# Summing the quadratic products of a group on DVE ahead of PE's product with ones, in a cross-attention kernel

## The chip, the core and the metric

The kernel runs on one core of a Trainium2 chip. The metric is device time in microseconds (us), the median of several executions. PE is the matrix engine (PEld its weight loads), DVE the vector engine, ACT the scalar engine, POOL the general engine, SP the engine that issues the DMA transfers. PE's granted clock has two levels here, 2.4 GHz (written 1.00) and 1.2 GHz (0.50).

## What is computed

Two layers of cross attention over 32 batches of 112 query rows (320 features, 20 heads of 16) and 375 context tokens of 512 features. The change touches layer 0 only, and in it the norm of a mean of the tokens:

```python
probs_t = softmax(q @ k_t * attn_scale)                # per head, over 371 text tokens
text_out = probs_t @ v_t
qsem = einsum('bhst,bte->bhse', probs_t, text_ehs)     # mean of the context tokens
qsem = qsem / max(norm(qsem), EPS)
sem = einsum('bhse,bne->bhsn', qsem, l2norm(ip_ehs))
probs_ip = softmax(q @ k_ip * attn_scale + 0.5 * sem) * spatial_mask
out = (text_out + probs_ip @ v_ip) @ W_out + b_out + x
```

Layer 1 attends to four segments of the same context with its own weights and adds its four outputs.

## The kernel before

The norm of qsem is not computed from qsem. With the Gram matrix G of a batch's context (G = ctx ctx^T, kept as a high part Gh and a low part Gl, only blocks on one side of the diagonal, doubled off it), the squared norm is a quadratic form of the unnormalized probabilities: the sum over tokens of prob x (G prob). The 371 tokens lie in three chunks of 125, 125 and 121 partitions. The heads go in five groups of four; one group's tile is 125 x (4 x 112) columns for each chunk.

For each group n of layer 0: **st0.n** computes the scores of three chunks on PE into `scores`, and ACT writes two exponentials of each chunk (`prob_hi` and `prob`, L816 and L818). **quad0.n.c** is the product of G with prob_hi for chunk c: 2, 4 or 6 matmuls on PE (L654) into a work bank; DVE makes 2 prob - prob_hi (L993) and multiplies it by the bank (L998) into `quad[:, n % 2, c, :]`. **pvz0.n** sums over tokens on PE into `heads_out`: prob with the values (L664, 12 matmuls), then the three chunks of quad with `quad_one`, a tile that has a one in column 21 (L670, another 12), each chunk after it has been written. ACT copies heads_out to `oT`, **on0.n** transposes it back, ACT copies that to `o0`. **root.0** (heads 0 to 15) and **root.1** (16 to 19) prepare the squared norm on DVE (L1004 to L1010), and POOL raises it to the power -0.5 (L441). **sem** (L1017 to L1028) makes the small softmax on DVE with one exponential on ACT. **pipT, ipo, attT0, out0, xT1, q1** take the result through PE, DVE and ACT in turn to layer 1's queries.

The steps run in one list, `ORDER`, for every engine: each engine walks through it and issues its own part of a step, in order. A prime marks a step for the next batch: **cT.c'** transposes a context chunk (ACT copies ctx_hi, DVE forms ctx_lo), **k0, v0, G, kT0** are the next batch's keys, values, Gram matrix and transposed keys. v1 and k1 are layer 1's values and keys, kT1 its transposed keys, nat a pass over the scores for the maximum, qAT and qBT transposed queries. An engine that waits holds back everything behind it in its own list.

PE writes most steps into three work banks in rotation (`WORK_BANKS`, `WorkBanks`): a step waits until the step three places before it in the list of bank steps has been emptied by its engine (`FREED_BY`). `banks.emptied(...)` is the semaphore wait that a given step's bank has been emptied. G reads ctx_hi and ctx_lo of all chunks; in the old order it comes behind k0.0', which waits for cT.2'.

Of the kernel before, what the change touches and what calls it, by code (L numbers as in the profile page):

```python
# [22 lines left out]
ALU = mybir.AluOpType  # L23
# [31 lines left out]


ORDER = [
# [10 lines left out]
]  # L68

CONTEXT = ("cT", "k0", "v0", "G", "kT0")  # L70
# [137 lines left out]
def cross_attention(nc, ins, out):  # L208
    with ExitStack() as ctx:
# [3 lines left out]
        def sem(name):  # L213
            return ctx.enter_context(nc.semaphore(name))
# [101 lines left out]
        kh0_done, kh1_done = Signal(sem("kh0_done"), NC), Signal(sem("kh1_done"), NC + 1)  # L316
        kA0_done, kA1_done = Signal(sem("kA0_done"), NG), Signal(sem("kA1_done"), NG)
        Gh_done = Signal(sem("Gh_done"), 2)
        kip_done = Signal(sem("kip_done"), 1)
        sq_sum, root_done = Signal(sem("sq_sum"), 2), Signal(sem("root_done"), 2)  # L320
        shift_done, e_done = Signal(sem("shift_done"), 1), Signal(sem("e_done"), 1)
# [160 lines left out]
        def _(pe):  # L482
# [34 lines left out]
            def context(where, b, step):  # L517

                stem, n, part, mark = parse(step)

                def same(other):

                    return other + mark

                if (stem, n) == ("cT", 0):
                    pe.wait_ge(ctx_in.sem, ctx_in.at(b, 16))
                if (stem, n) == ("kT0", 0):
                    pe.wait_ge(kip_in.sem, kip_in.at(b, 16))
                    pe.wait_ge(*banks.emptied(where, b, same("k0.2")))
                if (stem, n) == ("k0", 0):  # L530
                    pe.wait_ge(*banks.emptied(where, b, same("cT.2")))
                w = work_bank(where, b, step)
                if stem == "cT":
                    mm = transposes(w, [ctx_nat[:, n, e * P:(e + 1) * P] for e in range(EC)])
                elif stem in ("k0", "v0"):
                    mm = projection(w[0:TC, 0:C], slice(n * TC, (n + 1) * TC), slice(0, C), stem)
                elif (stem, n) == ("G", 0):
                    mm = projection(w[0:TC, 0:TP], slice(0, TC), slice(0, TP))
                elif (stem, n) == ("G", 1):
                    projection(w[0:TC, 0:T - TC], slice(TC, 2 * TC), slice(TC, T))  # L540
                    mm = projection(w[0:TC, T - TC:2 * (T - TC)], slice(2 * TC, T), slice(TC, T))
                elif stem == "kT0":
                    mm = transposes(w, [flat(khl[:, c, :, :, :], n) for c in range(NC)])
                mm.then_inc(work_full, 1)
# [17 lines left out]
            def attention(where, b, step):  # L562
# [85 lines left out]
                elif stem == "ipsc":  # L648
                    for g in range(NG):
                        mm = product(w[0:S, g * HG * NIP:(g + 1) * HG * NIP],  # L650
                                     [(qT[0][k][:, g, :], kip[k][:, g, :, :].rearrange("p h n -> p (h n)")) for k in range(2)])
                elif stem == "quad0":
                    rows = ROWS0[part]
                    mm = product(w[0:rows, 0:GW], [(G[0:ROWS0[j], j, part * TC:part * TC + rows], prob_hi[0:ROWS0[j], n % 2, j, :])  # L654
                                                   for j in range(part + 1) for G in (Gh, Gl)])
                elif stem == "pvz0":

                    if n >= 1:
                        pe.wait_ge(oT_done[0].sem, oT_done[0].at(b, n))
                    pe.wait_ge(prob_done.sem, prob_done.at(b, (n + 1) * NC))  # L660
                    for c in range(NC):
                        rows = ROWS0[c]
                        for j in range(HG):
                            nc.tensor.matmul(heads_out[j * HROWS:(j + 1) * HROWS, :], V0_flat[0:rows, c, value_columns(0, n * HG + j)],  # L664
                                             prob[0:rows, n % 2, c, j * S:(j + 1) * S], start=(c == 0), stop=False)
                    for c in range(NC):
                        rows = ROWS0[c]
                        pe.wait_ge(*banks.emptied(where, b, same(f"quad0.{n}.{c}")))
                        for j in range(HG):
                            mm = nc.tensor.matmul(heads_out[j * HROWS:(j + 1) * HROWS, :], quad_one[0:rows, :],  # L670
                                                  quad[0:rows, n % 2, c, j * S:(j + 1) * S], start=False, stop=(c == NC - 1))
                    mm.then_inc(heads_full.sem, 1)
                elif stem == "pv1":
                    buf = (NG + n) % 2
                    if n == 0:
                        pe.wait_ge(vobj_in.sem, vobj_in.at(b, 32))
                    if n >= 1 and part == 0:
                        pe.wait_ge(oT_done[1].sem, oT_done[1].at(b, n))
                    for c in range(NC) if part == 0 else ():
                        pe.wait_ge(prob_done.sem, prob_done.at(b, NG * NC + n * NC + c + 1))  # L680
                        for j in range(HG):
                            nc.tensor.matmul(sets_out[j * HROWS:(j + 1) * HROWS, 0, :], V1_flat[:, c, value_columns(1, n * HG + j)],  # L682
                                             prob[:, buf, c, j * S:(j + 1) * S], start=(c == 0), stop=(c == NC - 1))
                    for k, V, width in ((1, V1to[:].rearrange("p h t d -> p (h t d)"), 2 * D), (2, V1x, D)) if part == 1 else ():
                        for j in range(HG):
                            mm = nc.tensor.matmul(sets_out[j * HROWS:(j + 1) * HROWS, k, :],  # L686
                                                  V[:, (n * HG + j) * width:(n * HG + j) * width + HROWS],
                                                  prob[:, buf, 0, j * S:(j + 1) * S], start=True, stop=True)
                    if part == 1:
                        mm.then_inc(heads_full.sem, 1)  # L690
                elif stem == "on0":
                    mm = transposes(w, [oT[:, g % 2, 0, :] for g in natural_groups(n)])
                elif stem == "on1":

                    for k in range(3):
                        mm = nc.tensor.transpose(w[0:S, k * P:(k + 1) * P], oT[:, (NG + n) % 2, k, :], ident[:])  # L696
                elif stem == "pipT":
                    mm = transposes(w, [small["pip"][:].rearrange("p h n -> p (h n)")])
                elif stem == "ipo":
                    mm = product(w[0:S, 0:C], [(pipT[:], v_bd[:].rearrange("p h d -> p (h d)"))])  # L700
                elif stem in ("attT0", "attT1"):
                    mm = transposes(w, [att[layer][:, c0:c0 + rows] for c0, rows in KC])
                elif stem in ("out0", "out1"):
                    mm = product(w[0:S, 0:C], [(attT[:, k, :], wc[f"o{layer}"][:, k, :]) for k in range(len(KC))])
# [154 lines left out]
        def _(dve):  # L859
# [93 lines left out]
            def attention(where, b, step):  # L953
# [33 lines left out]
                elif stem == "quad0":  # L987

                    rows, k = ROWS0[part], n * NC + part
                    if n >= 2 and part == 0:  # L990
# [6 lines left out]
                    dve.wait_ge(two_done.sem, two_done.at(b, k + 1))  # L997
                    v.tensor_tensor(quad[0:rows, n % 2, part, :], w[0:rows, 0:GW], quad[0:rows, n % 2, part, :],  # L998
                                    ALU.mult).then_inc(freed_dve, 1)
                elif stem == "root":  # L1000

                    lo, hi = ROOT_HEADS[n]
# [101 lines left out]
```

## Time and profile before

| | us |
|---|---|
| median of 3 runs | 3056.27 (3056.21 to 3057.2) |
| profiled execution, its own time | 3058.5 |
| its span, first to last instruction | 3056.6 |
| PE busy | 2883.1 (94%) |
| PE weight loads busy | 2404.9 (79%) |
| DVE busy | 1942.4 (64%) |
| ACT busy | 1426.7 (47%) |
| POOL busy | 224.1 (7%) |

The mean granted clock is 0.99; it is below 1.00 only at the start and in the last batch. One batch takes about 92.3 us, and the order repeats in 31 of them; the last runs without the primed steps. Busy time of PE counts pipelined matmuls whose ends are modelled, so that a wait seen between starts is a little longer than the idle time printed for it.

### The profile page before, as it was taken

How to read it: one execution, taken by the hardware profiler on the slowest of the kernel's cores; microseconds unless marked ns; L12 is line 12 of the kernel's file. 1: busy time of each engine (PE TensorE's matmuls, PEld its weight loads, DVE VectorE, ACT ScalarE, POOL GpSimd, SP SyncE). 2: the span in 40 equal slices, each digit the busy share in tenths (PEclk: the TensorE clock that was granted, in tenths of full speed). 3: DMA queues.
4: the chain of work that ended last, by engine and by line, in shares of the span. 5: the costliest groups of instructions: out<-in, count | busy, mean ns of one | idle time of the engine just before them, and what ended most of it. 6: DMA issues, size and time to landing. Idle time of an engine off the chain costs nothing.

```text
span 3056.6 us, 83842 instructions
## 1 busy us (share of the span) xinstructions
PE 2883.1 (94%) x35748; PEld 2404.9 (79%) x35748; DVE 1942.4 (64%) x4334; ACT 1426.7 (47%) x3601; POOL 224.1 (7%) x169
## 2 busy tenths in 40 slices
PE   4999999999999999999999999999999999999997
PEld 3787778887788787788887878887878877888875
DVE  3666666666666666666666666666666666666664
ACT  2454444544454554454544444554444444545442
POOL 3000000000000000000000000000000000000000
PEclk8999999999999999999999999999999999999997
DMA  5000000000000000000000000000000000000000
GB/s 171 14 17 18 6 14 17 18 18 17 4 15 17 18 18 17 2 17 17 18 17 16 4 17 18 17 18 10 9 17 18 17 17 5 14 17 18 18 5 3
DMA packets 36942, 55.76 MB, mean 18 GB/s; under 512 B 5536, under 2 KB 23424, under 8 KB 36576
## 3 DMA queue, kind: packets, MB, share of 16 engines
q1 hardware_dynamic: 36576, 50.40, 5.2%
q8 instruction: 288, 4.72, 0.6%
q14 instruction: 78, 0.64, 0.1%
HBM read 44.33 MB, written 6.06 MB: 16 GB/s over the span
## 4 chain that ended last, share of the span: by engine, by line
PE 87%; DVE 5%; ACT 4%; issue 2%; SPq 1%; DMA 0%; DVEq 0%; ACTq 0%
PE work L486 54%; PE work L500 8%; PE scores L645 8%; PE heads_out L682 4%; PE heads_out L664 4%; PE scores L632 3%; PE heads_out L670 3%; DVE qB L981 2%; PE heads_out L686 2%; PE work L696 2%; ACT V L728 1%; DVE ctx_lo L904 1%; DVE Gl L904 1%; ACT Gh L728 1%; ACT ctx_hi L728 1%
## 5 line engine op out<-in xcount | busy, mean ns | idle before, releaser
L981 DVE TENSOR_REDUCE qB<-scores 112x4 fp32r<-112x16 f32 (+3 forms) x800 | 577.6, 774 | 98.9 <-PE scores L632 98.7
L818 ACT ACTIVATE prob<-scores 125x448 f32<-125x448 f32 (+1 forms) x960 | 497.5, 555 | 34.7 <-PE scores L645 31.3
L998 DVE TENSOR_TENSOR quad<-work,quad 125x448 f32<-125x448 f32 (+1 forms) x480 | 300.0, 625 | 190.9 <-PE work L486 161.0
L486 PE MATMUL work<-prob_hi,Gh 125*125 125x448 f32 (+1 forms) x960 | 370.3, 386 | 0.0
L486 PE MATMUL work<-prob_hi,Gl 125*125 125x448 f32 (+1 forms) x960 | 351.5, 366 | 0.0
L993 DVE SCALAR_TENSOR_TENSOR quad<-prob,prob_hi 125x448 f32<-125x448 f32 (+1 forms) x480 | 296.0, 617 | 28.8 <-ACT prob L818 28.8
L816 ACT ACTIVATE prob_hi<-scores 125x448 fp32r<-125x448 f32 (+1 forms) x480 | 267.9, 558 | 94.7 <-PE scores L645 94.7
L441 POOL TENSOR_TENSOR t_f<-t_sq,minus_half 112x16 f32<-112x16 f32 x64 | 124.2, 1957 | 2469.4 <-DVE t_sq L1006 2469.4
L728 ACT ACTIVATE khl<-work 125x320 fp32r<-125x320 f32 (+3 forms) x224 | 97.9, 437 | 404.0 <-PE work L486 404.0
L645 PE MATMUL scores<-qTA,kA 32*125 32x112 f32 (+1 forms) x3840 | 245.5, 284 | 1.7 <-ACT prob L818 1.6
L645 PEld LDWEIGHTS scores<-qTA,kA 32*125 32x125 f32 (+1 forms) x3840 | 186.3, 184 | 70.1 <-issue 57.5
L728 ACT ACTIVATE oT<-heads_out 128x112 f32<-128x112 f32 (+1 forms) x320 | 116.0, 362 | 259.2 <-PE heads_out L670 222.8
L645 PE MATMUL scores<-qTB,kB 32*125 32x112 f32 (+1 forms) x3840 | 230.2, 269 | 0.0
L486 PEld LDWEIGHTS work<-prob_hi,Gh 125*125 125x125 f32 (+1 forms) x960 | 177.7, 185 | 23.0
L486 PEld LDWEIGHTS work<-prob_hi,Gl 125*125 125x125 f32 (+1 forms) x960 | 177.3, 185 | 15.2
L645 PEld LDWEIGHTS scores<-qTB,kB 32*125 32x125 f32 (+1 forms) x3840 | 187.7, 185 | 0.0
L904 DVE SCALAR_TENSOR_TENSOR khl<-work,khl 125x320 fp32r<-125x320 f32 (+3 forms) x224 | 109.5, 489 | 119.7 <-ACT khl L728 119.6
L632 PE MATMUL scores<-kA,qTA 32*112 32x376 f32 x1280 | 138.5, 420 | 33.1 <-DVE qB L981 30.2
L500 PE MATMUL work<-ident,khl 125*128 125x125 f32 x960 | 150.5, 276 | 13.5 <-DVE V L929 13.3
L934 DVE SCALAR_TENSOR_TENSOR kB<-work,is_hi,row_of 128x375 fp32r<-128x375 f32 x160 | 91.6, 605 | 97.1 <-ACT kA L728 96.9
L975 DVE SCALAR_TENSOR_TENSOR kB<-work,is_hi,seg_rows 128x375 fp32r<-128x375 f32 x160 | 94.4, 607 | 86.4 <-ACT kA L728 85.3
L728 ACT ACTIVATE V<-work 125x320 f32<-125x320 f32 (+1 forms) x160 | 72.3, 452 | 160.7 <-PE work L486 160.7
(195 smaller groups left out, 6631.8 us busy)
## 6 DMA issues: line engine op xcount, KB each, us to landing
ctx_nat<-in_ctx SPq DMA_DIRECT2D x32, 750.0 KB
x_nat<-in_x SPq DMA_DIRECT2D x32, 140.0 KB, 8.5
out<-y_out SPq DMA_DIRECT2D x32, 140.0 KB, 2.0
v_bd<-sp_v_dram SPq DMA_DIRECT2D x32, 100.0 KB
khl<-sp_k_dram SPq DMA_DIRECT2D x96, 10.0 KB
sp_k_dram<-sp_k SPq DMA_DIRECT2D x3, 320.0 KB, 5.5
sp_nat<-in_ctx SPq DMA_DIRECT2D x12, 64.0 KB, 2.2
w_kip<-in_L_xattn_W_k_ip SPq DMA_DIRECT2D x1, 640.0 KB, 4.3
```

The costliest lines, as they stand in the source:

```text
L441: return nc.gpsimd.tensor_tensor(dst, src, minus_half[:].to_broadcast(src.shape), ALU.pow)
L486: mm = nc.tensor.matmul(dst, lhsT, rhs, start=(n == 0), stop=(n == len(pairs) - 1))
L500: mm = nc.tensor.transpose(dst[0:cols, col:col + rows], src, ident[0:rows, 0:rows])
L632: mm = nc.tensor.matmul(scores[0:S, j, 0:TP], qT[layer][0][mine, n, :], kA[layer][mine, n, :], start=True, stop=True)
L645: mm = nc.tensor.matmul(scores[0:rows, j, c * S:(c + 1) * S], keys[layer][mine, n, c * TC:c * TC + rows], qT[layer][half][mine, n, :], sta ...
L728: return nc.scalar.activation(dst, src, ACT.Copy, scale=scale)
L816: nc.scalar.activation(prob_hi[0:rows, buf, c, :].rearrange("p (h s) -> p h s", h=HG), src, ACT.Exp)\
L818: nc.scalar.activation(prob[0:rows, buf, c, :].rearrange("p (h s) -> p h s", h=HG), src, ACT.Exp)\
L904: return v.scalar_tensor_tensor(out=dst, in0=src, scalar=scale, in1=hi.bitcast(F32), op0=ALU.mult, op1=ALU.subtract)
L981: last = v.tensor_reduce(qB[:, n * HG:(n + 1) * HG, 1, s:s + 1], scores[0:S, 0:HG, t0:t1], AX_X, ALU.max, negate=True)
L993: v.scalar_tensor_tensor(out=quad[0:rows, n % 2, part, :], in0=prob[0:rows, n % 2, part, :], scalar=2.0, in1=prob_hi[0:rows, n % 2, part, ...
L998: v.tensor_tensor(quad[0:rows, n % 2, part, :], w[0:rows, 0:GW], quad[0:rows, n % 2, part, :], ALU.mult).then_inc(freed_dve, 1)
```

## The change

The two adds of each group are done by DVE: behind the product of chunk 1 and of chunk 2, quad of that chunk is added to quad of chunk 0, in place. Each add waits for the product just before it (its `emptied` semaphore, which DVE itself raises), and the second one for the first. PE's pvz0 then waits for both adds (`zadd_done`) and multiplies only chunk 0 with quad_one: 4 matmuls in place of 12.

The order is another one. Of what stands near the quads: v1.1, v1.0txt and v1.0ip are now between them in place of v1.2; cT.0' and cT.1' come before pvz0.4; between sem and pipT stand cT.2' and G.0' (before: v1.0ip, v1.0txt and kT1.3); the kT1 steps lie later, between pipT and xT1; v0.0' moves behind nat1.0, kT0.0' ahead of G.1', q0' ahead of st1.1. v0.0' and G.0' get the wait for cT.2' that k0.0' has.

```diff
-    "st0.0", "v1.2", "quad0.0.0", "quad0.0.1", "st0.1", "quad0.0.2", "quad0.1.0", "pvz0.0", "st0.2", "quad0.1.1",
...
+    "st0.0", "v1.1", "quad0.0.0", "quad0.0.1", "st0.1", "quad0.0.2", "quad0.1.0", "quad0.1.1", "pvz0.0", "st0.2",
+    "quad0.1.2", "quad0.2.0", "v1.0txt", "quad0.2.1", "pvz0.1", "st0.3", "quad0.2.2", "on0.1", "quad0.3.0", "quad0.3.1",
+    "pvz0.2", "st0.4", "on0.2", "quad0.3.2", "quad0.4.0", "pvz0.3", "quad0.4.1", "on0.3", "quad0.4.2", "v1.0ip", "root.0",
+    "cT.0'", "cT.1'", "pvz0.4", "ipsc", "on0.4", "root.1", "kT1.0", "v1.2", "sem", "cT.2'", "G.0'", "pipT", "ipo", "kT1.1",
+    "attT0", "kT1.2", "out0", "kT1.3", "kT1.4", "xT1", "q1", "k0.0'", "qAT1.0", "qAT1.1", "nat1.0", "v0.0'", "nat1.1",
+    "v0.1'", "xT0'", "nat1.2", "k0.1'", "nat1.3", "k0.2'", "nat1.4", "qBT1.0", "kT0.0'", "G.1'", "qBT1.1", "st1.0", "q0'",
+    "st1.1", "pv1.0.0", "pv1.0.1", "qAT0.0'", "kT0.1'", "kT0.2'", "st1.2", "pv1.1.0", "pv1.1.1", "kT0.3'", "on1.0", "st1.3",
...
+        zadd_done = Signal(sem("zadd_done"), NG * (NC - 1))
...
-                if (stem, n) == ("k0", 0):
+                if (stem, n) in (("k0", 0), ("v0", 0), ("G", 0)):
                     pe.wait_ge(*banks.emptied(where, b, same("cT.2")))
...
-                    for c in range(NC):
-                        rows = ROWS0[c]
-                        pe.wait_ge(*banks.emptied(where, b, same(f"quad0.{n}.{c}")))
-                        for j in range(HG):
-                            mm = nc.tensor.matmul(heads_out[j * HROWS:(j + 1) * HROWS, :], quad_one[0:rows, :],
-                                                  quad[0:rows, n % 2, c, j * S:(j + 1) * S], start=False, stop=(c == NC - 1))
+                    pe.wait_ge(zadd_done.sem, zadd_done.at(b, (n + 1) * (NC - 1)))
+                    for j in range(HG):
+                        mm = nc.tensor.matmul(heads_out[j * HROWS:(j + 1) * HROWS, :], quad_one[:],
+                                              quad[:, n % 2, 0, j * S:(j + 1) * S], start=False, stop=True)
...
                     v.tensor_tensor(quad[0:rows, n % 2, part, :], w[0:rows, 0:GW], quad[0:rows, n % 2, part, :],
                                     ALU.mult).then_inc(freed_dve, 1)
+                    if part >= 1:
+
+                        dve.wait_ge(*banks.emptied(where, b, step))
+                        if part >= 2:
+                            dve.wait_ge(zadd_done.sem, zadd_done.at(b, n * (NC - 1) + part - 1))
+                        v.tensor_tensor(quad[0:rows, n % 2, 0, :], quad[0:rows, n % 2, 0, :], quad[0:rows, n % 2, part, :],
+                                        ALU.add).then_inc(zadd_done.sem, 1)
```

## Rows read from the trace of the kernel before

**Rows 1.** The page, part 4: the chain that ended last, by engine

```profile
PE 87%; DVE 5%; ACT 4%; issue 2%; SPq 1%; DMA 0%; DVEq 0%; ACTq 0%
```

**Rows 2.** Stretches of one batch: length, busy PE, PEld, DVE, ACT, POOL; PEclk, DMA, GB/s

```profile
1579.68:1606.00 26.32, 26.32 (x441) 22.24 (x441) 17.94 (x31) 16.42 (x41) 0.00 (x0) 1.00 0.12 41
...
1579.68:1671.99 92.31, 88.91 (x1120) 74.30 (x1119) 59.92 (x134) 44.14 (x113) 6.27 (x5) 1.00 0.05 15
```

**Rows 3.** Timeline, PE's weight loads: start, length, operation, [idle before it and releaser]

```profile
1608.84 0.17 PEld L486 LDWEIGHTS work<-kipA,qTA 128*112 128x112 f32 x1 [0.39 <-ACT V L728]
1614.66 0.27 PEld L486 LDWEIGHTS work<-v_bd,pipT 80*112 80x112 f32 x2 [0.81 <-issue]
1616.04 0.27 PEld L500 LDWEIGHTS work<-ident,part 112*128 112x128 f32 x3 [1.10 <-DVE part L1032]
1619.65 0.27 PEld L500 LDWEIGHTS work<-ident,x 112*128 112x128 f32 x3 [0.39 <-DVE x L1036]
1621.03 1.35 PEld L486 LDWEIGHTS work<-w_q,xT 128*112 128x112 f32 x6 [0.68 <-ACT xT L728]
...
1629.27 0.21 PEld L632 LDWEIGHTS scores<-kA,qTA 32*112 32x112 f32 x4 [0.40 <-issue]
...
1632.14 0.21 PEld L632 LDWEIGHTS scores<-kA,qTA 32*112 32x112 f32 x4 [0.72 <-issue]
...
1642.99 0.63 PEld L500 LDWEIGHTS work<-ident,khl 125*128 125x128 f32 x6 [0.63 <-DVE V L929]
```

**Rows 4.** The chain that ended last in order of time: start, us on it

```profile
1586.98 0.58 PE heads_out L670 x24
```

**Rows 5.** Timeline of DVE in the quad stage of that batch

```profile
1582.88 0.62 DVE L998 TENSOR_TENSOR quad<-work,quad 125x448 f32<-125x448 f32 x1 [0.71 <-PE work L486]
1583.42 0.61 DVE L993 SCALAR_TENSOR_TENSOR quad<-prob,prob_hi 125x448 f32<-125x448 f32 x1
1584.13 0.62 DVE L998 TENSOR_TENSOR quad<-work,quad 125x448 f32<-125x448 f32 x1
...
1604.33 0.62 DVE L998 TENSOR_TENSOR quad<-work,quad 121x448 f32<-121x448 f32 x1 [0.30 <-PE work L486]
```

**Rows 6.** Instructions of tile part: count, ns min/median/max

```profile
L1048 DVE TENSOR_TENSOR part<-part x32: 477/479/493, 185.3 to 3047.2; 112x320 f32<-112x320 f32 x32
```

**Rows 7.** Timeline of all engines behind the quad stage of that batch

```profile
1606.18 0.19 DVE L1004 SCALAR_TENSOR_TENSOR t_least<-o 112x16 f32<-112x16 f32 x1 [1.23 <-ACT o L728]
...
1606.67 3.88 POOL L441 TENSOR_TENSOR t_f<-t_sq,minus_half 112x16 f32<-112x16 f32 x2 [77.79 <-DVE t_sq L1006]
...
1608.87 0.23 PE L486 MATMUL work<-kipA,qTA 128*112 128x16 f32 x1 [0.19 <-ACT V L728]
...
1609.85 0.39 PE L486 MATMUL work<-w_v1ip_hi,ctx_hi 128*125 128x320 f32 x1
...
1610.58 0.76 DVE L1017 TENSOR_TENSOR s_sem<-s_gip,t_f 112x80 f32<-112x80 f32 x1 [0.31 <-POOL t_f L441]
...
1611.69 0.31 PE L486 MATMUL work<-w_v1txt_hi,ctx_hi 128*77 128x320 f32 x1
...
1613.38 0.30 DVE L1028 SCALAR_TENSOR_TENSOR s_pip<-s_e,smask,t_rs 112x80 f32<-112x80 f32 x1
...
1621.32 0.68 DVE L904 SCALAR_TENSOR_TENSOR ctx_lo<-work,ctx_hi 128x500 fp32r<-128x500 f32 x1 [0.40 <-ACT ctx_hi L728]
```

**Rows 8.** The page, part 6: DMA issues, KB each, us to landing

```profile
x_nat<-in_x SPq DMA_DIRECT2D x32, 140.0 KB, 8.5
```

**Rows 9.** First and last batch: a wait in PE's timeline, then stretches as in rows 2

```profile
97.26 0.43 PE L632 MATMUL scores<-kA,qTA 32*112 32x376 f32 x4 [1.91 <-DVE qB L981]
...
98.00:99.00 1.00, 1.00 (x9) 1.00 (x8) 1.00 (x1) 0.55 (x1) 0.00 (x0) 0.81 0.00 0
...
102.00:103.00 1.00, 1.00 (x20) 0.94 (x17) 0.09 (x1) 0.54 (x2) 0.00 (x0) 0.99 0.30 35
...
3035.00:3040.00 5.00, 5.00 (x87) 4.22 (x87) 0.88 (x5) 2.24 (x5) 0.00 (x0) 0.50 0.00 0
```

12 rows, old and new, of the table ORDER are left out of this document.

## The prediction

> **What bounds the kernel now.** I read the chain of work that ended last first: PE has 87% of it [rows 1], so the span is PE's queue from end to end. Then the busy time by stretches for one batch in the middle (1579.68 to 1671.99, 92.31 us from one st0.0 to the next): PE is busy 88.91 of it, and all of the 26.32 us from st0.0 to the end of pvz0.4, at a granted clock of 1.00; DVE has 17.94 us of work there [rows 2]. So in that stage PE sets the pace and DVE waits for it. The timeline of PE's weight loads, cut to the rows with idle time, shows where PE waits in the rest of the batch: ipsc 0.39, ipo 0.81, attT0 1.10, xT1 0.39, q1 0.68, two nat1 steps 0.40 and 0.72, kT0.1' 0.63, together 5.1 us from start to start [rows 3]. Four of the eight belong to the chain sem, pipT, ipo, attT0, out0, xT1, q1, in which DVE, ACT and PE take turns.
>
> Below, t is the time since st0.0 of a batch began (1579.68 in [rows 2]).
>
> **Removed on PE.** The product with quad_one takes 0.58 us a group for three chunks [rows 4]. One chunk stays, so 2/3 of 0.58, 0.39 us, goes; five groups give 1.93 us a batch. All of it is on the path today.
>
> **Added on DVE: ten adds a batch.** The trace has no such add. Bounds: a sum of two SBUF tiles of 320 columns took 479 ns [rows 6], the two-input instruction of 448 columns from SBUF 0.61 [rows 5]. I take 0.61, since columns and operands are the same. The wait in front counts as well: where an instruction waits for the one just before it, the starts are 0.72 us apart (1583.42 to 1584.13), otherwise 0.54 (1582.88 to 1583.42) [rows 5]. Part 0 costs 0.72 + 0.54 = 1.26 us as now; parts 1 and 2 cost 0.72 + 0.72 + 0.54 = 1.98 each, because the add waits for the product. A group is 5.22 us of DVE against 3.78 now. The first product starts where it does now, at t = 3.2 (1582.88), as quad0.0.0 stands behind one v1 step in both orders. From there DVE has 5 x 5.22 - 0.72 = 25.4 us without a hole and is free for root.0 at t = 28.6. Behind each waiting add stand the next group's instructions in DVE's queue; PE waits for those by way of the banks, and pvz0 by way of zadd_done.
>
> **PE in the same stage.** It does five st0 (0.8 each), fifteen quad0 (2.45 a group), five shorter pvz0 (0.9), and now three v1 steps (1.84 each, 1609.85 to 1611.69 [rows 7]), three on0 and two cT' in place of one v1 and two on0. That fills the stage up to about t = 28: less than DVE's 28.6. So DVE becomes the bound here, by little. Followed step by step, quad0.3.1 waits some 0.4 us for the bank that quad0.2.2 frees on DVE, and pvz0.3 some 0.7 us for its second add: 1.1 us of waits (0.7 to 1.5) where there are none now.
>
> **The sem chain and G.0'.** From the start of root.0 on DVE (1606.18) over two POOL powers (3.88 us), the start of sem (1610.58) to the end of s_pip (1613.38 + 0.30) it takes 7.50 us [rows 7]. Nothing in it is changed. With root.0 at t = 28.6 it ends at t = 36.1. Until now three v1 steps and the kT1 steps cover it. The new order leaves PE, after pvz0.4 (which ends at t = 29.7), ipsc 0.98, on0.4 0.1, kT1.0 0.3, v1.2 1.84 and cT.2' 0.4, with the change-overs between them 3.7: it is through at t = 33.4. Next stands G.0', with its new wait: it needs ctx_lo of all three chunks. The third, cT.2', stands behind sem in DVE's queue (and its copy behind sem's exponential in ACT's), so its lo part of 0.68 us [rows 7] begins at t = 36.0, as s_pip drains, and G.0' at about 36.8. PE waits 3.4 us (2.2 to 4.0). Queued behind it are pipT, ipo and so all of the chain to q1, and at the other engines everything that these feed. v0.0', with the same new wait, comes long after and waits for nothing.
>
> **The rest of the batch.** The chain from pipT to q1 keeps its 3.0 us of waits [rows 3]: G.0' has moved ahead of it, and the kT1 steps now lie between its links in place of cT'. The 0.39 before ipsc goes (v1.0ip was copied long before), and so does the 0.63 before kT0.1', which now has q0' and two steps of layer 1 ahead of it. In the nat1 stage 1.1 become about 1.5 (1 to 2): v0.0' no longer covers the copy of qAT1.0 ahead of nat1.0. For the later part I allow 0.2. The two loads that SP issues on the steps moved (khl after kT1.4, x after q0') come no closer to their users than now; ctx_nat is the first load of a round (line 407), and x_nat, issued behind it, lands 8.5 us after its issue [rows 8], far ahead of cT.0' at t = 28. So I put the loads at nothing; if ctx_nat were late, cT.0' would hold pvz0.4 back for as long.
>
> **Sum without the clock.** Waits: 1.1 + 3.4 + 3.0 + 1.5 + 0.2 = 9.2 in place of 5.1, that is +4.1; work -1.9; net +2.2 us a batch (1.2 to 3.0). The last batch has no steps of a next one but the same later sem chain, so I count it alike: 32 x 2.2 = 70 us.
>
> **The clock.** A wait of 3.4 us is longer than any in the steady batches. What such a wait does is in the first batch: PE waited 1.91 us before nat0.4 (97.26), the granted clock went from 1.00 to 0.50 at about 98.6 and came back at 102.0, with PE busy throughout [rows 9]. So 3.4 us ran at 1.2 in place of 2.4 GHz, 1.7 us of work lost. The steady batches, with no single wait over 1.10, stay at 1.00 [rows 2, 3]. The new wait lies beyond the one that was followed by a fall. Bounds a batch: 0, and the price of a fall that outlasts G.0' (below); I take 1.7, the row's, in the 31 batches of the loop: 53 us. The page "TensorE: Matmul & The Clock Gate" of the Trainium skill, section "HAM oscillation — how this bites in real kernels", describes a loop in which each pass's wait for data halves the clock, so that the price comes anew each time. By it every batch pays, as taken here; by the rows of the steady batches alone none would, and the sum would end 53 us lower.
>
> **Total.** The profiled execution took 3058.5 us (span 3056.6 and 1.9 around it), 2.2 above the median of the runs, 3056.27. 3058.5 + 70 + 53 = 3181.5; less 2.2, 3179 on the scale of the median; I say 3180.
>
> **Rivals.**
> 1. *The clock holds.* The wait is there, but the dense work on both sides keeps the clock up. For it: 31 batches with waits adding up to 3 us in the chain don't lower it. Against it: the fall in [rows 9]. Time: 3126 (3095 to 3150).
> 2. *The clock stays low.* After a fall, G.0' is followed by short steps with waits between, not by dense work as in the first batch. In the last batch the clock was 0.50 from 3035 to 3040 although PE was busy all 5.00 us [rows 9]. Then G.0', out0, q1 and k0.0' run at half speed: two of 12 products (1.84 each [rows 7]) and two that I estimate at 1.4, 6.5 us a batch at the most in place of 1.7: up to 3330. A mix of both kinds of fall is what my upper end stands for.
> 3. *Faster: the sem chain is covered after all.* If ctx_lo of the third chunk is there when cT.2' is through on PE, the 3.4 us wait is gone, no fall follows, and 2.2 - 3.4 = -1.2 us a batch remains: 3018. The sum turns where the chain from root.0 to s_pip and ctx_lo ends 2.2 us earlier than worked out, at t = 34.6 in place of 36.8: DVE would have to be done with the ten adds 2.2 us earlier, 0.22 us less for each add with its wait; 0.34 less gives the whole 3018. For it: the chain's POOL part depends on when root.0 starts, not on PE. Against: the order of instructions in DVE's queue, and the durations in [rows 5], which hardly vary.
>
> **How the numbers follow.** The forecast, wait and short falls, has a chance of 0.50; rival 1 0.30; rival 2 0.08; rival 3 0.09; 0.03 that gains and waits cancel. The likeliest gives 3180. The range must reach to rival 1 with its lower end of 1.2 us a batch, 3095, and up to falls that on average cost 4.4 us a batch: 3180 + 31 x 2.7 = 3264, so 3095 to 3265; rival 3 and the long falls stay outside. About 0.2% (6 us) is what a measurement of this kernel can tell from no change: slower 0.88, same 0.03, faster 0.09.
>
> **What would show it.** PE: a group's last product of one chunk at 0.2 us. DVE: about 1.44 us more a group, no idle time between the products of a batch, busy share up by some 200 us. PE's waits: one of about 3 us a batch before G.0', released by ctx_lo on DVE, and small ones before quad0 and pvz0. Granted clock: dips below 1.00 behind that wait. Wrong if the wait before G.0' is under 2 us, if DVE idles in the quad stage, or if the clock stays at 1.00 and the time still lies above 3150.

## The result and the profile after

| | before | after |
|---|---|---|
| median, us | 3056.73 (4 runs) | 3201.74 (4 runs, 3200.2 to 3203.81) |
| ratio to before | 1 | 1.0474, 95% interval 1.0456 to 1.0492 |
| span of the profiled execution | 3056.6 | 3199.8 |
| mean granted clock | 0.990 | 0.961 |

The change makes the kernel 4.7% slower, some 145 us. The page of the changed kernel, busy time of each engine and then the chain that ended last, by engine (before: [rows 1] and the table of the profile):

```profile
PE 2918.9 (91%) x33188; PEld 2399.6 (75%) x33188; DVE 2149.0 (67%) x4654; ACT 1431.5 (45%) x3601; POOL 225.0 (7%) x169
...
PE 60%; DVE 27%; issue 5%; POOL 4%; ACT 3%; SPq 1%; DMA 0%; DVEq 0%; ACTq 0%
```

PE has 2560 products fewer (35748 to 33188) and is yet busy 36 us longer, at a lower clock. PE's share of the chain falls from 87% to 60%, DVE's rises from 5% to 27%, and DVE has 206.6 us more of work. The adds themselves, a group of the tile quad (count, ns min/median/max, first and last start, forms):

```profile
L1004 DVE TENSOR_TENSOR quad<-quad x320: 624/625/629, 109.4 to 3135.7; 125x448 f32<-125x448 f32 x160
```

One batch, as in [rows 2]: from st0.0 to the next st0.0, and from st0.0 to the end of DVE's quad stage and the ones of group 4; then stretches behind it. The columns are length, busy time of PE, PEld, DVE, ACT and POOL, PEclk, DMA:

```profile
1558.24:1654.33 96.09, 89.13 (x1039) 73.72 (x1039) 66.38 (x144) 44.23 (x113) 6.30 (x5) 0.98 0.04 14
1558.24:1587.15 28.91, 28.41 (x376) 23.79 (x380) 24.69 (x45) 17.88 (x44) 0.36 (x1) 1.00 0.11 38
1592.00:1594.00 2.00, 0.00 (x0) 0.00 (x0) 1.86 (x8) 0.75 (x2) 0.00 (x0) 1.00 0.00 0
1594.00:1596.00 2.00, 1.50 (x5) 1.51 (x6) 0.44 (x1) 0.00 (x0) 0.00 (x0) 0.53 0.00 0
1596.00:1598.00 2.00, 2.00 (x9) 1.97 (x8) 0.00 (x0) 0.00 (x0) 0.00 (x0) 0.62 0.00 0
1598.00:1600.00 2.00, 1.28 (x8) 0.58 (x5) 0.95 (x4) 0.68 (x3) 0.00 (x0) 1.00 0.00 0
```

Between 1592 and 1594 PE does nothing at all and DVE is busy almost throughout. Behind it the clock falls to 0.50 for 3.4 us, while PE runs G.0'. The weight loads of PE that had idle time before them, which answer to [rows 3] (the idle time and its releaser stand in brackets):

```profile
1575.63 0.18 PEld L487 LDWEIGHTS work<-prob_hi,Gh 125*125 125x125 f32 x1 [0.53 <-issue]
...
1581.33 0.16 PEld L669 LDWEIGHTS heads_out<-quad,quad_one 125*32 125x32 f32 x8 [0.56 <-DVE quad L1004]
...
1594.49 0.28 PEld L487 LDWEIGHTS work<-ctx_hi 128*125 128x125 f32 x1 [3.18 <-DVE ctx_lo L903]
...
1598.97 0.27 PEld L487 LDWEIGHTS work<-v_bd,pipT 80*112 80x112 f32 x2 [1.01 <-issue]
1599.68 0.31 PEld L501 LDWEIGHTS work<-ident,khl 125*128 125x128 f32 x3 [0.43 <-DVE V L928]
1600.35 0.27 PEld L501 LDWEIGHTS work<-ident,part 112*128 112x128 f32 x3 [0.36 <-DVE part L1038]
1601.58 1.35 PEld L487 LDWEIGHTS work<-w_o,attT 128*112 128x112 f32 x6 [0.63 <-ACT attT L727]
...
1604.09 0.27 PEld L501 LDWEIGHTS work<-ident,x 112*128 112x128 f32 x3 [0.23 <-DVE x L1042]
...
1605.19 1.35 PEld L487 LDWEIGHTS work<-w_q,xT 128*112 128x112 f32 x6 [0.83 <-ACT xT L727]
```

The first two are the waits of quad0.3.1 and pvz0.3 (for the first the profile names no releaser; the bank that it takes is freed by DVE's product that ends at 1575.51), the third is that of G.0', the rest belong to the chain from ipo to q1. And DVE's timeline from root.0 to that ctx_lo, which answers to [rows 7]:

```profile
1585.77 0.62 DVE L1004 TENSOR_TENSOR quad<-quad 121x448 f32<-121x448 f32 x1
1586.31 0.19 DVE L1010 SCALAR_TENSOR_TENSOR t_least<-o 112x16 f32<-112x16 f32 x1
...
1590.76 0.76 DVE L1023 TENSOR_TENSOR s_sem<-s_gip,t_f 112x80 f32<-112x80 f32 x1
...
1593.55 0.30 DVE L1034 SCALAR_TENSOR_TENSOR s_pip<-s_e,smask,t_rs 112x80 f32<-112x80 f32 x1
1593.77 0.67 DVE L903 SCALAR_TENSOR_TENSOR ctx_lo<-work,ctx_hi 128x500 fp32r<-128x500 f32 x1
```

root.0 follows the last add without a hole; ctx_lo of the third chunk comes behind s_pip. The same by groups over the whole run (engine, what waited <- what released it: us in total, times, longest):

```profile
PE work L487 <- DVE ctx_lo L903: 93.2, 32, 3.2
...
PE heads_out L669 <- DVE quad L1004: 10.3, 32, 0.3
...
PE work L487 <- DVE quad L997: 6.3, 32, 0.3
```

The length of a batch is read below from s_pip. It is written once a batch, so the first and the last start of its 32 instances give the mean of 31 batches: before 92.38 us, after 96.90 us. The two lines are those of before and of after:

```profile
L1028 DVE SCALAR_TENSOR_TENSOR s_pip<-s_e,smask,t_rs x32: 301/302/302, 135.3 to 2999.0; 112x80 f32<-112x80 f32 x32
L1034 DVE SCALAR_TENSOR_TENSOR s_pip<-s_e,smask,t_rs x32: 301/302/303, 139.6 to 3143.4; 112x80 f32<-112x80 f32 x32
```

The span is 143 us longer: 31 x 4.52 = 140, the way to the first s_pip 4.3 more, and 1.2 less behind the last.

### The profile page after: what moved, and what is told of

Read it like the earlier page. It is cut to its first block, busy times and chain, and to the rows that moved or that the text cites. A ratio compares the mean times of both kernels' runs of the same rounds, so it can differ in the third digit from the quotient of the medians.

```text
span 3199.8 us, 79267 instructions
## 1 busy us (share of the span) xinstructions
PE 2918.9 (91%) x33188; PEld 2399.6 (75%) x33188; DVE 2149.0 (67%) x4654; ACT 1431.5 (45%) x3601; POOL 225.0 (7%) x169
## 4 chain that ended last, share of the span: by engine, by line
PE 60%; DVE 27%; issue 5%; POOL 4%; ACT 3%; SPq 1%; DMA 0%; DVEq 0%; ACTq 0%
PE work L487 36%; DVE qB L980 7%; PE scores L646 7%; PE work L501 6%; DVE quad L997 5%; DVE quad L992 4%; POOL t_f L442 4%; PE heads_out L681 4%; PE scores L633 3%; DVE quad L1004 2%; PE heads_out L685 2%; PE work L695 2%; PE heads_out L665 1%; DVE part L1049 1%; ACT kA L727 1%
## 5 line engine op out<-in xcount | busy, mean ns | idle before, releaser
L487 PE MATMUL work<-ctx_hi 128*125 128x250 f32 (+1 forms) x384 | 138.7, 361 | 93.2 <-DVE ctx_lo L903 93.2
L727 ACT ACTIVATE kA<-work 128x375 fp32r<-128x375 f32 x320 | 149.2, 492 | 132.1 <-PE work L501 130.4
L1004 DVE TENSOR_TENSOR quad<-quad 125x448 f32<-125x448 f32 x320 | 200.0, 625 | 11.0
L903 DVE SCALAR_TENSOR_TENSOR Gl<-work,Gh 125x125 fp32r<-125x125 f32 (+3 forms) x160 | 43.6, 306 | 203.7 <-ACT Gh L727 203.7
```

The source lines that it names most:

```text
L487: mm = nc.tensor.matmul(dst, lhsT, rhs, start=(n == 0), stop=(n == len(pairs) - 1))
L727: return nc.scalar.activation(dst, src, ACT.Copy, scale=scale)
L1004: v.tensor_tensor(quad[0:rows, n % 2, 0, :], quad[0:rows, n % 2, 0, :], quad[0:rows, n % 2, part, :], ALU.add).then_inc(zadd_done.sem, 1)
```

## The experiments

All are compared with the kernel before, run on the same chip at the same time (medians 3054.87 to 3056.1 us). "Batch" is the mean from first to last s_pip.

| kernel | median, us | ratio, 95% interval | batch, us | clock |
|---|---|---|---|---|
| e1_fill | 3143.67 | 1.0277 to 1.0307 | 95.01 | 0.987 |
| e2_ct2_first | 3092.25 | 1.0108 to 1.0138 | 93.37 | 0.988 |
| e3_adds_old_order | 3178.53 | 1.0389 to 1.0423 | 96.19 | 0.991 |
| e4_order_only | 3234.65 | 1.0572 to 1.0603 | 98.04 | 0.967 |
| e5_covered | 3239.97 | 1.0587 to 1.0623 | 98.19 | 0.955 |
| e6_one_add | 3081.02 | 1.0067 to 1.0097 | 93.16 | 0.991 |
| e7_covered_no_adds | 3228.64 | 1.0547 to 1.0579 | 97.54 | 0.979 |
| e8_one_add_cover | 3114.40 | 1.0178 to 1.0205 | 94.27 | 0.981 |
| e9_ct2_kt | 3100.87 | 1.0135 to 1.0162 | 93.63 | 0.984 |
| e10_cover_no_adds | 3122.68 | 1.0203 to 1.0231 | 94.49 | 0.978 |
| e11_ct2_kt_one_add | 3123.73 | 1.0205 to 1.0233 | 94.23 | 0.983 |
| e12_two_groups | 3046.91 | 0.9959 to 0.9982 | 92.11 | 0.991 |

### What the clock costs: products without use

```diff
+                if (stem, n) == ("G", 0) and where == "loop":
+                    for i in range(18):
+                        nc.tensor.matmul(heads_bank[0:TC, 0:C], w_hi["k0"][:, i % EC, 0:TC],
+                                         w_hi["v0"][:, i % EC, 0:C], start=True, stop=True)
```

> The changed kernel, with 18 dense products of constant weights into the idle heads_out bank just before G.0' in the 31 loop batches (0.147 us each, 2.6 us; nobody reads them). PE's wait for ctx_lo stays as long, but PE is busy in most of it. Theory (the wait costs 2.2 us a batch, and what is lost beyond that is the granted clock that falls behind it): the clock stays at 1.00 in the loop, a batch takes about 94.6 us, the time is about 3130 us. Rival (the clock has little to do with it, the other waits of the new order make up the loss): the time stays near 3200 us, whatever the clock does.

Measured against the kernel before of the same session, the loss of 145 us became one of 89: 56 are back. In 27 of the 31 batches the clock stays at 1.00, and these are all but a few 94.7 us long; four have one fall of 3.4 us and are 96.3 to 96.7 long. One of the 27, from one s_pip to the next, in the columns of before, and the wait that is left ahead of G.0':

```profile
1757.72:1852.42 94.70, 90.40 (x1055) 74.95 (x1054) 66.34 (x144) 44.22 (x112) 6.29 (x5) 1.00 0.05 14
```

```profile
PE work L487 <- DVE ctx_lo L906: 11.3, 32, 1.5
```

The chain on DVE is as late as ever; PE only isn't idle in the meantime. So 94.70 us is the changed kernel's batch without a fall (the one batch of its own that has none takes 94.67), and the falls cost 96.90 - 94.70 = 2.2 us a batch, 68 us in all.

### What makes the wait: the order behind sem

One swap in the order of the changed kernel:

```diff
-    "root.1", "kT1.0", "v1.2", "sem", "cT.2'", "G.0'", "pipT", "ipo", "kT1.1",
+    "root.1", "kT1.0", "v1.2", "cT.2'", "sem", "G.0'", "pipT", "ipo", "kT1.1",
```

> The changed kernel with cT.2' ahead of sem in the order (one swap; PE's own order stays). Theory (G.0' waits because the third ctx_lo stands behind sem in DVE's queue): ctx_lo starts when ACT's copy is done, G.0' starts some 1.6 us earlier and the wait shrinks from 3.2 to about 1.5 us; sem ends about 2 us later, so that pipT waits some 0.9 us; a batch takes about 94 us, the clock falls in few batches, the time is 3100 to 3130 us. Rival (the wait is for POOL's powers, whichever step stands first): the wait before G.0' stays near 3 us and the time near 3200 us.

```profile
PE work L487 <- DVE ctx_lo L903: 46.8, 32, 1.5
```

The wait halves (93.2 to 46.8), falls of the clock are left in 2 batches of 31, and 108 us of 145 are back, more than the theory gave. A batch without a fall takes 93.23. So the place of the third ctx_lo behind sem makes most of the loss. The half of the wait that is left is the third chunk's own way: in one batch PE is through with cT.2' at 1539.68, ACT's copy ends at 1540.31 and DVE's lo part at 1541.09.

### The adds without the new order, and the new order without the adds

The diff of e3_adds_old_order is the change without its lines of the order; that of e4_order_only is those lines and the waits of k0, v0 and G for cT.2', without the adds.

> The adds on DVE with the order of before. Theory (DVE bounds the quad stage, 25.4 us from its first product to root.0): pvz0.0 to pvz0.4 wait for their adds 0.2 to 1.9 us each, pvz0.4 ends 3 us later than before, the later chain moves with it, G.0' waits for nothing; a batch takes about 95.3 us, the time is about 3155 us, more if the clock falls in some batches. Rival (the adds are cheap, it is the order alone that loses): below 3056 us, by up to the 62 us of PE work that is removed.

> The new order (with its two waits) without the adds: PE sums three chunks as before. Theory: PE bounds the quad stage again and reaches G.0' later, root.0 starts about 1 us earlier; the wait before G.0' shrinks to some 1.4 us but stays; a batch takes about 93.8 us, the time is about 3100 us, 30 more if the clock falls in many batches. Rival (the order is harmless, the adds alone lose): 3056 us within 10.

e3_adds_old_order: the clock stays at 1.00 in all batches, and PE waits for DVE in four groups of five, by 3.7 us a batch (118.8 / 32). The batch grew by 3.8 us and is 0.9 longer than expected: the mechanism was right, its size too small.

```profile
PE heads_out L669 <- DVE quad L1004: 118.8, 128, 1.9
...
PE work L487 <- DVE quad L997: 22.5, 32, 0.7
```

e4_order_only was a miss. I had thought that the chain to G.0' would begin earlier by what DVE saves, and that the wait would shrink. It hardly does, and the kernel is slower than with the adds:

```profile
PE work L486 <- DVE ctx_lo L904: 92.6, 32, 3.0
```

DVE's timeline in one of its batches, which begins at 1865.42, shows where it waits:

```profile
1892.84 0.18 DVE L1004 SCALAR_TENSOR_TENSOR t_least<-o 112x16 f32<-112x16 f32 x1
...
1895.22 1.26 DVE L904 SCALAR_TENSOR_TENSOR ctx_lo<-work,ctx_hi 128x500 fp32r<-128x500 f32 x2 [1.86 <-ACT ctx_hi L728]
1897.30 0.24 DVE L986 COPY s_ip<-work 112x80 f32<-112x80 f32 x1 [0.81 <-PE work L486]
1897.78 0.17 DVE L1004 SCALAR_TENSOR_TENSOR t_least<-o 112x4 f32<-112x4 f32 x1 [0.24 <-ACT o L728]
...
1899.26 0.76 DVE L1017 TENSOR_TENSOR s_sem<-s_gip,t_f 112x80 f32<-112x80 f32 x1
...
1902.05 0.30 DVE L1028 SCALAR_TENSOR_TENSOR s_pip<-s_e,smask,t_rs 112x80 f32<-112x80 f32 x1
1902.27 0.67 DVE L904 SCALAR_TENSOR_TENSOR ctx_lo<-work,ctx_hi 128x500 fp32r<-128x500 f32 x1
```

root.0 does begin 0.65 us earlier (t = 27.42, with the adds 28.07). But then DVE waits 1.86 us for cT.0' and 0.81 for ipsc, which stand in PE's queue with the longer sums ahead of them, and sem begins at t = 33.84, with the adds at 32.52. The reason is POOL's second power, for which sem waits and which itself waits for root.1. With the adds the two powers run without a gap, without them POOL is idle for 2.00 us ahead of the second; the first line is the changed kernel's, the others are of this batch:

```profile
1586.79 3.94 POOL L442 TENSOR_TENSOR t_f<-t_sq,minus_half 112x16 f32<-112x16 f32 x2 [77.12 <-DVE t_sq L1012]
...
1893.32 2.90 POOL L441 TENSOR_TENSOR t_f<-t_sq,minus_half 112x16 f32<-112x16 f32 x1 [76.47 <-DVE t_sq L1006]
1898.22 1.01 POOL L441 TENSOR_TENSOR t_f<-t_sq,minus_half 112x4 f32<-112x4 f32 x1 [2.00 <-DVE t_sq L1006]
```

root.1 needs on0.4 of PE, so the chain hangs on PE here. Without a fall its batch is 96.07 us, so in the new order the adds gain 96.07 - 94.70 = 1.4 us a batch.

### Orders meant to cover the chain

The main moves, cut from longer lines; kT1.2 and kT1.3 also lie one place further forward:

```diff
-    "quad0.4.2", "v1.0ip", "root.0", "cT.0'", "cT.1'", "pvz0.4", "ipsc", "on0.4", "root.1", "kT1.0", "v1.2", "sem", "cT.2'", "G.0'", "pipT", "ipo", "kT1.1",
+    "quad0.4.2", "v1.0ip", "v1.2", "root.0", "cT.0'", "cT.1'", "cT.2'", "pvz0.4", "ipsc", "on0.4", "root.1", "kT1.0", "sem", "G.0'", "v0.0'", "pipT", "kT1.1", "ipo",
...
-    "nat1.4", "qBT1.0", "kT0.0'", "G.1'", "qBT1.1",
+    "G.1'", "nat1.4", "qBT1.0", "kT0.0'", "qBT1.1",
```

> The changed kernel with another order of the tail of the loop: all three copies of cT and v1.2 stand ahead of pvz0.4, so that the last chunk of root, which waits for what PE does behind pvz0.4, finds the third chunk's ctx_lo already made; and G.0' and v0.0' stand behind the chain from the second root to sem and s_pip, so that PE has products while DVE makes pip. Both adds of each group stay on DVE. Theory (the wait at G.0' and the low clock behind it come from the place of the chain in the order, not from the adds): no wait over 1.5 us ahead of G.0', no fall of the clock in most batches, a batch of some 91 us from s_pip to s_pip, 3010 to 3045 us in all. Rival (DVE with the adds is the bound whatever the order, 25 us of quadratic work and some 8 us of the chain behind it): the waits come back at other places, at the products on heads or at q1, a batch of 93 us or more, 3070 us or more.

> The order of e5_covered, but PE sums the three chunks as in the kernel before and DVE adds nothing. Together with e5_covered it tells what the adds are worth in an order that covers the chain. Theory (PE is the bound there, and the adds take 1.9 us a batch from PE): 91.9 to 92.5 us a batch, some 3045 us (3030 to 3060), 0.5 to 1.5 us a batch more than e5_covered. Rival (the adds hurt also there, by DVE's 25 us): e7_covered_no_adds is the faster of the two.

Both theories missed. The wait at G.0' is gone, but others came, the largest one, as I read it from the order, by my own move of G.1' ahead of nat1.4: qBT1.0 now stands right behind nat1.4 and waits for its maxima, 2.3 us a batch. No run tried that move alone. In e5_covered:

```profile
PE work L501 <- DVE qB L980: 74.9, 32, 2.7
```

A batch without a fall is 95.09 us with the adds (3 of 31) and 96.41 without (13 of 31), so that the adds gain 1.3 us there too, but the clock falls more often with them and the whole is slower. The sign of e7_covered_no_adds' rival came out, for another reason than it gave. And that waits come back at other places is what e5_covered's rival said, but the adds are not their cause: the wait of qBT1.0 is 74.5 us without them.

The next two start from the better order of e2_ct2_first.

```diff
-    "cT.2'", "sem", "G.0'", "pipT", "ipo", "kT1.1",
+    "cT.2'", "sem", "kT1.1", "G.0'", "pipT", "ipo",
```

> The kernel of e2_ct2_first (the changed kernel with cT.2' ahead of the chain) with kT1.1 moved ahead of G.0', where 1.5 us of waiting for ctx_lo were left. Theory (the wait is covered by kT1.1, nothing else is late): the wait at G.0' falls to 0.3 to 0.7 us, a batch of 92.2 to 92.7 us, 3060 to 3075 us. Rival (what is late is DVE itself, with the adds ahead of the chain): pipT and its successors wait by as much as G.0' did, and 3085 to 3100 us stay.

> The order of e9_ct2_kt with one add per group in place of two; PE sums two chunks. Theory (in this order the chain from root to s_pip hangs on PE's products behind pvz0.4, and PE's work is the bound): PE has some 0.97 us a batch more and nothing is given back, 0.5 to 1.2 us a batch more than e9_ct2_kt, that is 16 to 37 us more. Rival (the 3.1 us that DVE has less bring the chain forward): 15 to 40 us less than e9_ct2_kt, which would be under the kernel before.

e9_ct2_kt went the rival's way: the wait at G.0' falls from 46.8 to 36.8 us, and attT0, which waited 3.8 in all, now waits 18.8. e11_ct2_kt_one_add came out as the theory had it: 22.9 us slower than e9_ct2_kt, 0.6 us a batch. In this order too an add more is a gain.

### Fewer adds in the old order

One add per group (chunk 1 to chunk 0; PE sums the result and chunk 2). The kernels of this section that have adds also keep the change's waits of v0.0' and G.0' for cT.2'; in the old order both stand behind k0.0', which has that wait already.

```diff
+                    for c in (0, 2):
+                        rows = (TC, TC, ROWS0[2])[c]
+                        pe.wait_ge(*((zadd_done.sem, zadd_done.at(b, n + 1)) if c == 0
+                                     else banks.emptied(where, b, same(f"quad0.{n}.{c}"))))
...
+                    if part == 1:
+                        dve.wait_ge(*banks.emptied(where, b, step))
+                        v.tensor_tensor(quad[0:rows, n % 2, 0, :], quad[0:rows, n % 2, 0, :], quad[0:rows, n % 2, part, :],
+                                        ALU.add).then_inc(zadd_done.sem, 1)
```

> The kernel before with its own order, in which DVE adds only the product of the second chunk to that of the first, and PE sums two chunks. PE loses 5 times 0.19 us = some 0.97 us a batch; DVE gains 5 adds of 0.625 us, a group of some 4.5 us. Theory (DVE with two adds ran at 5.2 us a group against some 4 us that PE needs between the groups, and cost 3.75 us a batch in the old order; with one it is about at PE's pace): a batch of 91.7 to 92.3 us, 3030 to 3055 us. Rival (each add costs what the other costs, some 1.9 us a batch): 94.2 us a batch, some 3113 us.

Between the two: 0.8 us a batch slower than before, 3.0 faster than with two adds. The second add costs far more than the first. The ones wait in two groups of five, 1 and 4; the loads of one batch:

```profile
1604.55 0.16 PEld L671 LDWEIGHTS heads_out<-quad,quad_one 121*32 121x32 f32 x8 [0.33 <-DVE quad L999]
...
1618.67 0.16 PEld L671 LDWEIGHTS heads_out<-quad,quad_one 121*32 121x32 f32 x8 [0.96 <-DVE quad L999]
```

From there two ways: cover the wait of group 4, or leave the add away where PE waits. First the cover, with its control without adds:

```diff
-    "on0.2", "quad0.4.2", "pvz0.4", "on0.3", "root.0", "kT1.0", "kT1.1", "v1.1", "on0.4",
+    "on0.2", "quad0.4.2", "on0.3", "v1.1", "pvz0.4", "root.0", "kT1.0", "kT1.1", "on0.4",
```

> The kernel of e6_one_add (old order, one add per group) with on0.3 and v1.1 moved ahead of pvz0.4, so that PE has some 1.3 us of other products while DVE ends the add of the fifth group. In e6_one_add the product of ones with that group waited 0.96 us, and the batch was 0.75 us longer than in the kernel before. Theory (that wait is what is left of the add's price): the wait falls under 0.4 us, a batch of 92.1 to 92.5 us, 3045 to 3063 us. Rival (the end of the add sets root and so the chain, whatever PE does in between): the time moves to the products behind s_pip, 3075 to 3085 us.

> The kernel before with the one move of e8_one_add_cover and no adds: on0.3 and v1.1 ahead of pvz0.4. The control for e8_one_add_cover. In the kernel before no wait stands ahead of the ones of the fifth group, so theory: nothing to cover, 3050 to 3062 us. Rival (root.0, which then stands behind less work of PE, ends sooner and takes time from the chain to s_pip): 0.3 to 0.6 us a batch less, 3038 to 3047 us.

Both missed. The wait that was to be covered did go (the weight loads' waits for quad ahead of the ones fall from 42.1 to 11.0 us in all), but the control shows what it cost: the move alone costs 2.1 us a batch, more than it costs with the add. v1.1 no longer lies between kT1.1 and kT1.2, the transposes of khl come to wait for DVE's kB of an earlier one, 1.0 us a batch, and the clock, which had not fallen, falls behind that in 21 batches. In e10_cover_no_adds:

```profile
PE work L500 <- DVE kB L975: 32.2, 32, 1.3
```

Then the other way: adds in groups 0 and 2 alone, all else as in the kernel before. Group 3, where the ones did not wait either, has none.

```diff
+ADDED = (0, 2)
...
+                    for c in (0, 2) if n in ADDED else range(NC):
+                        rows = ROWS0[c]
...
+                    if part == 1 and n in ADDED:
+                        dve.wait_ge(*banks.emptied(where, b, step))
+                        v.tensor_tensor(quad[0:rows, n % 2, 0, :], quad[0:rows, n % 2, 0, :], quad[0:rows, n % 2, part, :],
+                                        ALU.add).then_inc(zadd_done.sem, 1)
```

> The kernel before with its own order; DVE adds the second chunk's product to the first's in groups 0 and 2 alone, and PE sums three chunks in groups 1, 3 and 4. In e6_one_add the ones waited for DVE in group 1 (0.33 us) and in group 4 (0.96 us), and nowhere over 0.31 us else. Theory (an add is free where DVE is waiting for PE, and costs where PE waits for DVE): PE loses 2 times 0.19 us a batch and no wait comes back, a batch of 91.8 to 92.1 us, 3038 to 3050 us, under the kernel before. Rival (a shift of any product disturbs the steps behind it, as in e10_cover_no_adds, whose batch grew by 1 us without an add): 92.5 us a batch or more, 3062 us or more.

As the theory had it: 3046.91 us, 0.3% under the kernel before and below it by more than the interval. The page and the tile s_pip:

```profile
PE 2871.7 (94%) x35236; PEld 2389.8 (78%) x35236; DVE 1982.1 (65%) x4398; ACT 1425.5 (47%) x3601; POOL 222.2 (7%) x169
```

```profile
L1034 DVE SCALAR_TENSOR_TENSOR s_pip<-s_e,smask,t_rs x32: 302/302/302, 135.2 to 2990.6; 112x80 f32<-112x80 f32 x32
```

PE is busy 11.4 us less than before (32 x 2 x 0.19 = 12), a batch is 0.27 us shorter, and the waits of PE's weight loads for quad ahead of the ones, 42.1 us in e6_one_add, are gone. It is the best of the kernels tried, and what is left of the idea.

## Why the prediction was right, and where it was not

**DVE becomes the bound of the stage: as predicted.** The ten adds take 0.625 us each (0.61 taken). From the first product at 1561.43 to root.0 at 1586.31 DVE needs 24.9 us (25.4 predicted), with one hole of 0.16. quad0.3.1 and pvz0.3 wait 0.53 and 0.56 us (0.4 and 0.7).

**The wait before G.0': as predicted.** root.0 at t = 28.07 (28.6), 7.54 us to the end of s_pip (7.50), G.0' at t = 36.25 (36.8), a wait of 3.18 us (3.4), released by ctx_lo on DVE. e2_ct2_first shows that the place of cT.2' behind sem makes half of it (93.2 to 46.8 us in all).

**The rest of the batch: more than I allowed.** The waits from ipo to q1 add up to 3.5 us (3.0 taken). In the nat1 stage 0.75, 0.39, 0.40 and 0.70, together 2.2 (1.5). Still the net without the clock comes out, 94.70 - 92.38 = 2.3 us a batch (2.2), but by luck in part: two terms missed and nearly cancel. Of the 90.40 us that PE is busy in e1_fill's batch some 2.6 are the products without use, so 87.8 are left, 1.1 less than before [rows 2] and not 1.9. And idle time of the weight loads is not all lost to PE: its own time without work rose from 3.40 [rows 2] to 6.9 us, 3.5 in place of the 4.1 that I had summed.

**The clock: the mechanism right, the term too small.** The step "I take 1.7, the row's, in the 31 batches of the loop: 53 us" measured 2.2 us a batch, 68 us. The clock fell in 30 of 31 batches. By the page "TensorE: Matmul & The Clock Gate" of the Trainium skill, section "HAM oscillation — how this bites in real kernels", each pass of such a loop pays anew; the trace agrees, with 30 of 31. In 15 batches it had the one low phase of 3.4 us that I had taken from the first batch [rows 9], but in 7 it was low for 6.8 us and in 8 for 10.2, as in this stretch:

```profile
1689.70:1699.90 10.20, 8.66 (x26) 6.67 (x27) 3.02 (x8) 2.15 (x7) 0.00 (x0) 0.50 0.00 0
```

So longer falls, as in rival 2, came in half of the batches; the batches with 10.2 take 97.9 us on average, so that the longest falls cost 3.2 us (97.9 - 94.7) and not 6.5. Of the 20 us from my sum, 3181.5, to the profiled execution, 3201.5, the clock makes 15, the loop without the falls 4, and what lies ahead of the first s_pip and behind the last 1. Rival 1, a clock that holds, would have been some 3134 (3201.7 - 68).

**Rival 3's turning point was wrong.** I wrote that 0.22 us less for each add, with its wait, would turn the sum, and 0.34 less give 3018, and had for it that the POOL part depends on when root.0 starts, not on PE. That does not hold for the second power. e4_order_only takes the adds away altogether (and gives PE its longer sums back), and the wait stays 2.9 us a batch: the second power waits for root.1 and so for PE. No run makes the adds faster with all else kept, but the trace of the change bounds what that would give. Its first power ends at 1589.69 if it takes the 2.90 us of e4_order_only, and root.1 is done at 1589.64: a faster DVE gains only as much as PE comes forward with it, by the 1.1 us that PE's loads wait for DVE in that stage at the most (an estimate), half of the 2.2 that the turn needs. e2_ct2_first halves the wait by the order and is still 1.2% slower; with the 46.8 us that are left gone too it would be at some 3045 (an estimate), not at 3018.

**What the adds are worth** depends on who waits, as one table of batches without a fall of the clock shows:

| order | no adds | two adds in all | one a group | two a group |
|---|---|---|---|---|
| before | 92.4 | 92.1 | 93.1 | 96.1 |
| e9_ct2_kt's | | | 93.7 | 93.2 |
| e5_covered's | 96.4 | | | 95.1 |
| the change's | 96.1 | | | 94.7 |

In the old order DVE's work lies just under PE's and the adds push it over. In the new order PE has more work in that stage, and each add pays; but the new order takes 3.7 us a batch (96.07 - 92.38) before any add, and the adds give 1.4 of them back. The other way round, the adds take 3.8 in the old order, and the new order gives 1.5 of them back. So each half alone costs more than both together, 2.3, and the loss can't be charged to one of them.

**Open.** Why PE's 0.97 us a batch with one add a group turned into +0.8 is settled only in part: the waits of the ones explain 1.3 of the 1.8. What makes a fall last 3.4, 6.8 or 10.2 us was not tested. Which order would cover the chain and keep the clock was not found; every one tried has a wait somewhere else.

## What to carry to other kernels

Work moved off the busiest engine pays where that engine does not come to wait for it. Idle time of the receiver did not tell where: in the kernel before, DVE waited for PE 1.10 us ahead of the second chunk's product of group 1 and 1.07 ahead of that of group 2, and with one add a group PE's ones waited in group 1 and not in group 2. So try the move in each repetition of the stage, look where the giver then waits, and move only elsewhere, as with the two adds in groups 0 and 2. Before an order is changed to make room, test the order alone: here it cost 3.7 us a batch, more than the whole saving of 1.9. And where an engine's queue has a long dependent chain, anything placed behind it for another engine's next step is late by the whole chain; one swap was worth 108 us.

## What the runs showed of the hardware

Low phases came as 3.4 us or two and three times that, with no other length in the loop of the changed kernel. And the length of a wait alone does not tell whether a fall follows. In e3_adds_old_order none followed waits of up to 1.9 us, and in e2_ct2_first two in 31 followed 1.5 us. In e5_covered the clock fell without one over 0.83 us ahead of it, as these lines of its PE timeline and its stretches show:

```profile
733.25 0.29 PE L501 MATMUL work<-ident,s_pip 112*80 112x112 f32 x1 [0.68 <-DVE s_pip L1034]
733.92 0.54 PE L501 MATMUL work<-ident,khl 125*128 125x125 f32 x3 [0.38 <-DVE V L928]
...
736.15 0.82 PE L501 MATMUL work<-ident,part 112*128 112x112 f32 x3 [0.83 <-DVE part L1038]
```

```profile
733.00:735.00 2.00, 1.38 (x8) 0.98 (x9) 0.86 (x4) 0.79 (x3) 0.00 (x0) 1.00 0.00 0
736.00:738.00 2.00, 1.85 (x7) 1.49 (x8) 0.61 (x2) 0.86 (x3) 0.00 (x0) 0.50 0.00 0
```

Eighteen products whose result nobody reads made the changed kernel some 56 us faster, by keeping PE busy in a wait of 3 us.
